# Graph attention: the search for tile ends in the node stage, and pick masks by VectorE

## The chip, the core and the metric

The kernel runs on one core of a Trainium2 chip. The metric is the device time of one execution in microseconds. TensorE, VectorE (DVE), ScalarE (ACT), GpSimd (POOL) and the DMA-issuing SyncE (SP) each run their own list of instructions in order, and they wait for each other by semaphores. The profile gives, for one profiled execution, the start and duration of each instruction and what ended the idle time before it.

## The reference

12500 nodes with 128 features, 212500 edges sorted by their end node `dst`, 8 heads of 16. Cut to what is computed:

```python
h = relu(layernorm(x))
q, v = h @ Wq.T + bq, h @ Wv.T + bv          # per node
k    = edge_attr @ Wk.T + bk                 # per edge
in_m, out_m, diag_m = (q[src]*k).sum(-1), (q[dst]*k).sum(-1), (q[src]*q[dst]).sum(-1)   # per edge and head
att  = edge_weight ** lam
score = (softmax_by_dst(in_m) + softmax_by_dst(out_m) + softmax_by_dst(diag_m)) * att
agg  = segment_sum(score[..., None] * v[dst], dst)
out  = x + leaky_relu(agg @ Wo.T + bo, 0.1)
```

As `v[dst]` is the same for all edges of a node, the kernel needs one score for each node and head: the sum over the node's edges, which lie side by side.

## The kernel before, in words

**Node stage** (`node_pass`). 98 tiles of 128 nodes in 14 steps of seven. VectorE takes the statistics, ACT normalises, TensorE turns the tile (L313) and projects it to q and v (L321), VectorE adds the biases (`take_qv`, L392), SP stores both tables. VectorE runs the steps in pairs (`pair`), with the statistics of later steps ahead of the takes. Between pair 0 and pair 1 it makes the per-edge masks and the attention weights. Beside this POOL and VectorE make `near`, for each edge five bfloat16 rows: the end node's offset `rel` from the first end node of its row of 128 edges, the square of `rel` in two parts, and ones. It goes to the table `near_tab`.

**Edge loop** (`edge_pass`). 104 units of 2048 edges, a unit in four groups of 512 (`NG`), four units unrolled (`QUAD`) in one loop body. For each group `n`:
- POOL gathers the four tiles of source rows of q from `q_tab` by the edges' `src` (L671). Its ring has eight groups; a place comes free when TensorE has turned that group (`qs_turned`).
- TensorE turns them (`turn`, into the only bank of `qs_ps`, after the products of the group before).
- The rows q[dst] of the group lie in a window of 128 nodes that SP loads (L643). TensorE computes (rel - node)^2 by two small matmuls of `near_sb` with a constant (`squares`, L731), ACT makes relu(1 - square), a mask of zeros and ones (`pick_mask`, L824), and TensorE picks the rows by a matmul of window and mask (`pick`, L756). ACT copies them (`take_qd`, L837).
- TensorE projects the edge features to keys (`keys`, L743), ACT adds the bias (`take_k`, L831).
- VectorE multiplies (`products`, L937 and L941), TensorE sums over each head (`sums_of_heads`, L720).

After each unit VectorE scans with maximum and sums (`running_max`, `running_sums`), TensorE turns the results (L777), ACT stores them to `state`. TensorE's order in a group is: turn(g), the turn of a finished unit's sums, squares(g+2), pick(g+1), keys(g+1), sums_of_heads(g-1). ACT's is: pick_mask(g+2), take_qd(g+1), take_k(g+1), then the unit's own work. ACT also counts once per unit, for one of 99 columns of nodes, how many of 1664 first end nodes of tiles lie below (`count_tiles`, L842).

**Join and tile search.** A unit's scans run along 128 edges; rows that are a node's continuation from the row before are mended after the loop (`join_ends`, `join_fix`, with one gathered and scattered block of `state`). To find each node's last edge, VectorE turns ACT's counts into tile numbers (`find_tiles`, two units before the end), POOL gathers those tiles of `dst_rows` in nine batches of eleven gathers (`batch`, L686), VectorE counts in each of them the edges up to the node (`count`, L1011 and L1015). The first two batches are issued once the units' buffers that they reuse are free, still in the loop; batch m waits for count m-2. `place` works out the row of `state` for each node in 20 small operations (L1076 to L1121).

**Out stage** (`out_pass`). 14 steps of seven tiles: POOL gathers each node's last state by `last_i`, VectorE makes the score, TensorE turns and projects, VectorE adds.

Each of the three passes is a block of its own: its engines all end before the next begins.

Of the kernel before, what the change touches and what calls it, by code (L numbers as in the profile page):

```python
# [67 lines left out]
def gnn_kernel(nc, x, idx, dst_rows, dst_prev, dst_first, tile_first, ea, dist, wqvT, bqv, wkT, bk, woT, bo, lam,  # L68
               ident_in, iota_in, square_in, heads_in, out):
    q_tab = nc.dram_tensor("q_tab", (NPAD + P, F), F32, kind="Internal").ap()  # L70
    near_tab = nc.dram_tensor("near_tab", (NSUP * SLOT, 5, WIDE * NG, T), BF16, kind="Internal").ap()
# [9 lines left out]
    with ExitStack() as ctx:  # L81
# [11 lines left out]
        square_sb = sb("square_sb", [5 * SLOT, SLOT, P], BF16)  # L93
        first_f = sb("first_f", [P, T])
        nid = sb("nid", [P, NCOL + 1])
        nidh = sb("nidh", [P, NCOL])
# [12 lines left out]
def node_pass(nc, env):  # L109
    ident, wk_sb, bk_col, heads, square_sb, first_f, nid, nidh = (env[k] for k in (  # L110
        "ident", "wk_sb", "bk_col", "heads", "square_sb", "first_f", "nid", "nidh"))
# [6 lines left out]
    with ExitStack() as ctx:  # L118
# [26 lines left out]
        first_i = sb("first_i", [P, T], I32)  # L145
# [11 lines left out]
        rel2_i = sb("rel2_i", [P, T], I32)  # L157
        rel2 = power
        high_i, low_i = dst_i[:, 0, :], dst_i[:, 1, :]
        near = sb("near", [P, 5, T], BF16)  # L160
# [6 lines left out]

        def by_chunk(tile):
            return tile[:, :].rearrange("p (c i) -> p c i", i=P)
# [17 lines left out]
        first_in = sem("first_in")  # L187
        step = sem("step")
        pool_step = sem("pool_step")
        pool_made = sem("pool_made")  # L190
        parts_ready = sem("parts_ready")
# [13 lines left out]
        def _(sp):  # L205
# [9 lines left out]

            load(0, 0)
# [8 lines left out]
            sp.dma_start(square_sb[:, :, :].rearrange("k s p -> k (s p)"), env["square_in"]).then_inc(consts, 16)  # L225
# [4 lines left out]
            sp.dma_start(first_i[:, :], dst_first[:, 0:T].to_broadcast([P, T])).then_inc(first_in, 16)  # L230
# [21 lines left out]
            sp.wait_ge(near_out, 16 * 5)  # L252
# [7 lines left out]
        def _(act):  # L260
# [41 lines left out]
            act.wait_ge(near_ready, 4)  # L302
# [5 lines left out]
        def _(pe):  # L308
# [14 lines left out]

            pe.wait_ge(consts, 16 * NLOAD)
            turn(0, 0)
            turn(1, 1)
# [9 lines left out]
        def _(pool):  # L336
            nc.gpsimd.memset(near[:, 3:5, :], 1.0).then_inc(near_ready, 1)
# [12 lines left out]
            nc.gpsimd.tensor_copy(near[:, 2, :], rel[:, :]).then_inc(near_ready, 1)  # L350
# [10 lines left out]
        def _(dve):  # L361
# [35 lines left out]
            def pair(w, ahead):  # L397

                for b in range(2):
# [993 lines left out]
```

## Time and profile before

| what | us |
|---|---|
| median of 3 runs | 3417.17 (3414.5 to 3417.69) |
| profiled execution | 3413.62 |
| its span, first to last instruction | 3411.8 |
| busy: TensorE, VectorE, ScalarE, GpSimd | 2258.2, 1484.7, 1307.1, 1828.0 |
| granted TensorE clock, mean | 0.783 of full speed |
| DMA, mean over the span | 479.00 MB, 140 GB/s |

An engine's busy time leaves out its waits. "Idle before" is the time an engine stood still ahead of the instructions of a row, and the name behind the arrow is what ended most of it: an instruction's result, a DMA, "issue" (nothing that the profile shows), or "remote" (a semaphore event that the profile gives to no instruction).

### The profile page before, as it was taken

Reading aid. Unit: us, or ns where it says so; the run is one execution under the profiler, and the core shown is the slowest. Engines: PE = TensorE matmul, PEld = TensorE weight load, DVE = VectorE, ACT = ScalarE, POOL = GpSimd, SP = SyncE. Lnnn points to the kernel's source line nnn. Section 1 sums busy time; section 2 is a strip of 40 time slices with the busy share of each in tenths; the row PEclk is TensorE's granted clock in tenths of the full one; section 3 lists DMA queues with packets and bytes.
Section 4 is the critical chain, followed back from the end, with each engine's and each line's share of the span. In section 5 each row is a group of like instructions: output and inputs, shape, how many; then the busy total and the mean of one; then the engine's idle time right before and its main releaser. Section 6 shows DMA issues by size and latency. Waiting matters only on the chain. (4 is left out here: it accounts for less than half of the span.)

```text
span 3411.8 us, 51273 instructions
## 1 busy us (share of the span) xinstructions
PE 2258.2 (66%) x14844; PEld 1195.4 (35%) x14844; DVE 1484.7 (44%) x2064; ACT 1307.1 (38%) x2539; POOL 1828.0 (54%) x1888
## 2 busy tenths in 40 slices
PE   4446777777676777777767767777777776753034
PEld 3223333333333333333333333333333333321033
DVE  6324444444444444444444444444444444434255
ACT  4324444344444444444444444444434444432000
POOL 2155555555555555555555555555555555554564
PEclk8778888788887878788878788887787878866555
DMA  5644444444444444554444445445454444431234
GB/s 192 188 140 144 146 143 142 144 142 145 144 146 143 149 142 149 154 148 146 141 144 146 147 142 152 147 147 155 133 153 145 141 144 142 143 89 55 59 105 140
DMA packets 282323, 479.00 MB, mean 140 GB/s; under 512 B 88003, under 2 KB 200525, under 8 KB 268862
## 3 DMA queue, kind: packets, MB, share of 16 engines
q1 hardware_dynamic: 205566, 290.54, 27.4%
q0 software_dynamic: 59616, 119.35, 14.2%
q10 hardware_dynamic: 16992, 67.77, 5.1%
q14 instruction: 134, 1.10, 0.1%
q8 instruction: 15, 0.25, 0.0%
HBM read 391.12 MB, written 86.28 MB: 140 GB/s over the span
## 5 line engine op out<-in xcount | busy, mean ns | idle before, releaser
L671 POOL DMA_INDIRECT qsrc<-q_tab,idx_sb x1664 | 1607.1, 966 | 1367.5 <-issue 456.3
L937 DVE SCALAR_TENSOR_TENSOR prod<-k_ps,bk_col,kq 128x512 f32<-128x512 f32 x416 | 311.4, 748 | 1601.4 <-ACT kq L831 666.4
L743 PE MATMUL k_ps<-ea_sb,wk_sb 128*128 128x512 f32 x832 | 587.7, 795 | 174.2 <-DVE prod L937 156.7
L756 PE MATMUL qd_ps<-onehot,window 64*128 64x128 f32 x6656 | 590.5, 327 | 106.7 <-issue 75.8
L756 PEld LDWEIGHTS qd_ps<-onehot,window 64*128 64x128 f32 x6656 | 497.9, 225 | 220.4 <-issue 182.1
L777 PE MATMUL t_ps<-ident,sums 128*128 128x128 f32 x936 | 202.7, 336 | 512.7 <-ACT rows L866 420.4
L941 DVE TENSOR_TENSOR prod<-qs_ps,kq 128x1024 f32<-128x1024 f32 x416 | 506.1, 1217 | 65.1 <-remote 40.7
L824 ACT ACTIVATE onehot<-sq_ps 128x512 f32<-128x512 f32 x416 | 247.8, 596 | 735.2 <-remote 435.9
L837 ACT COPY kq<-qd_ps 128x512 f32<-128x512 f32 x416 | 243.3, 585 | 734.2 <-remote 548.0
L720 PE MATMUL lg_ps<-prod,heads 128*32 128x384 f32 x3328 | 411.5, 571 | 0.7 <-DVE prod L941 0.7
L831 ACT ACTIVATE kq<-k_ps,bk_col 128x512 f32<-128x512 f32 x416 | 287.2, 690 | 199.6 <-PE k_ps L743 134.1
L777 PEld LDWEIGHTS t_ps<-ident,sums 128*128 128x128 f32 x936 | 126.9, 168 | 563.6 <-ACT rows L866 410.7
L766 PE MATMUL qs_ps<-ident,qsrc 128*128 128x128 f32 x1664 | 304.4, 307 | 30.1 <-issue 21.8
L766 PEld LDWEIGHTS qs_ps<-ident,qsrc 128*128 128x128 f32 x1664 | 193.4, 152 | 340.7 <-issue 319.6
L743 PEld LDWEIGHTS k_ps<-ea_sb,wk_sb 128*128 128x128 f32 x832 | 150.6, 227 | 245.7 <-DVE prod L937 120.6
L720 PEld LDWEIGHTS lg_ps<-prod,heads 128*32 128x32 f32 x3328 | 69.7, 115 | 407.6 <-issue 371.9
L731 PE MATMUL sq_ps<-near_sb,square_sb 10*128 10x256 bf16 x832 | 184.5, 305 | 41.9 <-DMA near_sb<-near_tab 31.3
L972 DVE TENSOR_TENSOR_SCAN sums<-max_ps,terms 128x387 f32<-128x387 f32 x208 | 189.0, 950 | 3.6
L842 ACT ACTIVATE sign_out<-first_f,nidh 128x1664 bf16<-128x1664 f32 x104 | 174.4, 1677 | 0.0
L866 ACT COPY rows<-t_ps 128x384 f32<-128x384 f32 x312 | 149.8, 480 | 6.1 <-PE t_ps L777 6.1
L1213 POOL DMA_INDIRECT st<-state,last_b x98 | 97.5, 995 | 72.8 <-DVE last_b L1268 46.0
L1223 PE MATMUL hT_ps<-ident,hv 128*128 128x128 f32 x98 | 24.2, 423 | 158.1 <-DVE hv L1287 152.8
(149 smaller groups left out, 1295.7 us busy)
## 6 DMA issues: line engine op xcount, KB each, us to landing
ea_sb<-in_ea SPq DMA_DIRECT2D x104, 1024.0 KB
window<-q_tab SPq DMA_DIRECT2D x1664, 64.0 KB
state<-rows ACTq DMA_DIRECT2D x104, 576.0 KB
pa_sb<-pa_tab SPq DMA_DIRECT2D x104, 258.0 KB
qsrc<-q_tab,idx_sb POOLq DMA_INDIRECT x1664
xs<-in_x SPq DMA_DIRECT2D x28, 448.0 KB, 4.0
q_tab<-qs SPq DMA_DIRECT2D x14, 448.0 KB, 2.5
v_tab<-vs SPq DMA_DIRECT2D x14, 448.0 KB, 3.4
```

The lines of the kernel that those rows point to most:

```text
L671: pool.indirect_dma_start(out=qsrc[:, r, j, :], out_offset=None, in_=q_tab, in_offset=bass.IndirectOffsetOnAxis(ap=idx_sb[:, q, g * GRP + ...
L720: t = nc.tensor.matmul(lg_ps[2 * SUP * j:2 * SUP * (j + 1), 0:A * P], heads[:, g, :], prod[:, m % 2, :, j * P:(j + 1) * P], start=g == 0, ...
L743: nc.tensor.matmul(k_ps[:, :], wk_sb[:, :], ea_sb[:, p, g * GRP * P:(g + 1) * GRP * P], start=True, stop=True).then_inc(k_ready, 1)
L756: t = nc.tensor.matmul(qd_ps[:, half, w_, :], window[k, r, w_, s, :], onehot[k, m % 2, at:at + P], start=s == 0, stop=s == SLOT - 1)
L766: t = nc.tensor.transpose(qs_ps[:, j * P:(j + 1) * P], qsrc[:, r, j, :], ident[:, :])
L777: t = nc.tensor.transpose(t_ps[:, a * P:(a + 1) * P], sums[:, b, k, a, 1:W1], ident[:, :])
L824: nc.scalar.activation(onehot[:, m % 2, :], sq_ps[:, :], ACT.Relu, bias=1.0, scale=-1.0).then_inc(onehot_ready, 1)
L831: nc.scalar.activation(kq[:, m % 2, 0, :], k_ps[:, :], ACT.Identity, bias=bk_col[:, 0:1]).then_inc(k_copied, 1)
L837: nc.scalar.copy(by_half(kq[:, m % 2, 1, :]), qd_ps[:, :, 0:WIDE, :]).then_inc(qd_copied, 1)
L937: nc.vector.scalar_tensor_tensor(out=prod[:, g % 2, 2, :], in0=k_ps[:, :], scalar=bk_col[:, 0:1], in1=kq[:, g % 2, 1, :], op0=ALU.add, op1 ...
L941: nc.vector.tensor_tensor(prod[:, g % 2, 0:2, :], qs_ps[:, :].unsqueeze(1).to_broadcast([P, 2, GRP * P]), kq[:, g % 2, :, :], ALU.mult).th ...
L972: s = nc.vector.tensor_tensor_scan(sums[:, b, k, :, :].rearrange("p a i -> p (a i)"), max_ps[:, :, :].rearrange("p a i -> p (a i)"), terms ...
```

## The change

**Tile search.** `count_tiles` and its sign trick go from ACT. In the node stage SP loads the 1664 first end nodes as 128 x 13 (`first_i`) and a ramp 0..127. VectorE splits each into row and column by five small operations and makes three sets of marks with compares (`mark_tiles`, ahead of the first statistics), TensorE sums them in one accumulation of 26 bfloat16 matmuls, VectorE takes the tile numbers (`take_tiles`). POOL issues the nine batches of gathers into a buffer of their own, VectorE's `count(w - 1)` stands behind `pair(w)` for w = 1 to 6, and the last three counts stand at the end. The loop over pairs on VectorE is unrolled for that. `place` runs ahead of the edge loop.

**Pick masks.** `near` now holds, in bfloat16, rel and rel - 1, made by two POOL operations. `near_sb` is a broadcast: for each unit two DMAs write the same 4 KB to 64 partitions each. VectorE's `pick_mask` compares it with a per-partition node number `node_col` in one `tensor_scalar` (bfloat16 in, float32 out) that also writes out a sum. It stands behind `products` of two groups before. The square matmuls, their PSUM bank and ACT's mask go.

**Turned sources.** `qs_ps` has two banks; TensorE's order in a group begins with turn(g+1), which waits for the products of two groups before.

The core of the diff:

```diff
 # SP, node stage: small loads first
+            sp.dma_start(first_i[:, :], dst_first.rearrange("o (p c) -> (o p) c", c=NCH)).then_inc(first_in, 16)
+            sp.dma_start(ramp[:, :], env["ramp_in"].to_broadcast([P, P])).then_inc(first_in, 16)
-            sp.dma_start(first_i[:, :], dst_first[:, 0:T].to_broadcast([P, T])).then_inc(first_in, 16)
-            sp.wait_ge(near_ready, 4)
-            for j in range(5):
-                sp.dma_start(near_tab[:, j, :, :], near[:, j, :]).then_inc(near_out, 16)
+            sp.wait_ge(near_ready, SLOT)
+            for a in range(NSUP * SLOT):
+                sp.dma_start(near_tab.rearrange("a c m s i -> a m c (s i)")[a], ...).then_inc(near_out, 16)
 # TensorE, node stage
+            pe.wait_ge(marks_ready, 4)
+            for c in range(NCH):
+                nc.tensor.matmul(tiles_ps, at_row[:, c, :], under_col[:, c, :], start=c == 0, stop=False)
+            for c in range(NCH):
+                m = nc.tensor.matmul(tiles_ps, over_row[:, c, :], ones[:, :], start=False, stop=c == NCH - 1)
+            m.then_inc(tiles_counted, 1)
             pe.wait_ge(consts, 16 * NLOAD)
             turn(0, 0)
+            pe.wait_ge(tiles_ready, 2)
             turn(1, 1)
 # POOL, node stage
+            def batch(m):
+                pool.wait_ge(tiles_ready, 2)
+                need(pool, rows_used, m - 1)
+                pool.sem_inc(pool_turns, 1)
+                for j in range(LB):
+                    pool.indirect_dma_start(out=rows_i[:, m % 2, j * P:(j + 1) * P], out_offset=None, in_=dst_rows,
+                                            in_offset=bass.IndirectOffsetOnAxis(
+                                                ap=tile_i[:, m * LB + j:m * LB + j + 1], axis=0)
+                                            ).then_inc(rows_in[m % 2], 16)
+            for j in range(SLOT):
+                nc.gpsimd.tensor_scalar(near[:, :, j, :], by_chunk(rel[:, :]), float(j), None, ALU.subtract).then_inc(near_ready, 1)
+            batch(0)
+            batch(1)
+            for m in range(2, NB):
+                batch(m)
 # VectorE, node stage
+            mark_tiles()
             node_stats(0, 0, 0)
+            take_tiles()
             node_stats(1, 0, 1)
-            with dve.Fori(1, NSTEP // 2 - 2) as w:
-                pair(w, 2)
-            pair(NSTEP // 2 - 2, 1)
-            pair(NSTEP // 2 - 1, -1)
+            for w in range(1, NSTEP // 2):
+                pair(w, min(2, 2 * (NSTEP // 2 - 1 - w) - 1))
+                count(w - 1)
...
+            for m in range(NSTEP // 2 - 1, NB):
+                count(m)
 # SP, edge loop
-                need(sp, squares_ready, NG * (u - QUAD + 1))
-                sp.dma_start(near_sb[:, q, :, :], near_v[...]).then_inc(near_in[q], 16)
+                need(sp, onehot_ready, NG * (u - QUAD + 1))
+                for half in range(SLOT):
+                    sp.dma_start(near_sb[half * KP:(half + 1) * KP, q, :, :].rearrange("p m i -> p (m i)"),
+                                 near_tab[...].to_broadcast([KP, WIDE * NG * SLOT * P])).then_inc(near_in[q], 16)
 # TensorE, edge loop
             def turn(h, q, m):
-                need(pe, prods_ready, n)
+                need(pe, prods_ready, n - 1)
-                    t = nc.tensor.transpose(qs_ps[:, j * P:(j + 1) * P], qsrc[:, r, j, :], ident[:, :])
+                    t = nc.tensor.transpose(qs_ps[:, m % 2, j * P:(j + 1) * P], qsrc[:, r, j, :], ident[:, :])
                 for g in range(NG):
-                    turn(h, q, g)
+                    if exists(h, q, g + 1):
+                        turn(h, q, g + 1)
...
-                    if exists(h, q, g + 2):
-                        squares(h, q, g + 2)
 # ACT, edge loop
-                    if exists(h, q, g + 2):
-                        pick_mask(h, q, g + 2)
...
-                    if g == 3:
-                        count_tiles(QUAD * h + q)
 # VectorE, edge loop
+            def pick_mask(h, q, m):
+                n = NG * (QUAD * h + q) + m
+                p, g = (q + m // NG) % QUAD, m % NG
+                if g == 0:
+                    dve.wait_ge(near_in[p], 16 * SLOT * (h + (q + m // NG) // QUAD + 1))
+                need(dve, qd_ready, n - 1)
+                nc.vector.tensor_scalar(onehot[:, m % 2, :].rearrange("p (w n) -> p w n", w=WIDE),
+                                        near_sb[:, p, :, :].rearrange("p (w g) n -> p g w n", g=NG)[:, g, :, :],
+                                        node_col[:, 0:1], None, ALU.is_equal, ALU.add, accum_out=picked[:, m % 2:m % 2 + 1]
+                                        ).then_inc(onehot_ready, 1)
                 for g in range(NG):
                     products(h, q, g)
+                    if exists(h, q, g + 2):
+                        pick_mask(h, q, g + 2)
 # POOL and VectorE behind the loop: no batches, no counts
-            pool.wait_ge(tiles_ready, 1)
-            for b in range(2):
-                pool.wait_ge(k_ready, NG * (NCOL - QUAD + 1 + b))
-                batch(b, b)
-            with pool.Fori(1, NB // 2) as m:
-                batch(2 * m, 0)
-                batch(2 * m + 1, 1)
...
-            for m in range(4):
-                count(m)
             join_ends()
-            for m in range(4, NB - 1):
-                count(m)
             join_fix()
-            count(NB - 1)
```

## Rows read from the trace of the kernel before

**Rows 1.** Table by stage: us, busy us of each engine, PEclk, DMA share, GB/s
```profile
0.00:141.70 141.70, 62.84 (x294) 51.95 (x294) 79.67 (x305) 61.51 (x131) 19.90 (x16) 0.85 0.62 204
...
1000.00:2000.00 1000.00, 736.27 (x4962) 376.17 (x4962) 443.27 (x542) 430.82 (x833) 563.15 (x578) 0.82 0.49 146
...
3101.50:3226.00 124.50, 3.52 (x14) 1.94 (x14) 39.42 (x67) 1.72 (x5) 82.27 (x86) 0.50 0.17 46
```

**Rows 2.** The page's costliest groups: busy us, mean ns, idle before and releaser
```profile
L671 POOL DMA_INDIRECT qsrc<-q_tab,idx_sb x1664 | 1607.1, 966 | 1367.5 <-issue 456.3
L937 DVE SCALAR_TENSOR_TENSOR prod<-k_ps,bk_col,kq 128x512 f32<-128x512 f32 x416 | 311.4, 748 | 1601.4 <-ACT kq L831 666.4
...
L824 ACT ACTIVATE onehot<-sq_ps 128x512 f32<-128x512 f32 x416 | 247.8, 596 | 735.2 <-remote 435.9
...
L731 PE MATMUL sq_ps<-near_sb,square_sb 10*128 10x256 bf16 x832 | 184.5, 305 | 41.9 <-DMA near_sb<-near_tab 31.3
...
L842 ACT ACTIVATE sign_out<-first_f,nidh 128x1664 bf16<-128x1664 f32 x104 | 174.4, 1677 | 0.0
```

**Rows 3.** Summary of waits, 300 to 2950 us: total us, times, longest
```profile
ACT kq L837 <- remote: 468.0, 107, 13.3
...
POOL qsrc L671 <- remote: 404.4, 164, 3.8
```

**Rows 4.** Timeline of the loop, 1525 to 1539 us: start, duration, operation, idle
```profile
1525.57 0.91 SPq L629 DMA_DIRECT2D near_sb<-near_tab  x1
...
1527.43 1.16 PE L756 MATMUL qd_ps<-onehot,window 64*128 64x128 f32 x16
...
1528.34 11.28 SPq L643 DMA_DIRECT2D window<-q_tab  x8
...
1534.36 0.95 POOL L671 DMA_INDIRECT qsrc<-q_tab,idx_sb  x1 [0.30 <-issue]
1537.06 0.59 ACT L837 COPY kq<-qd_ps 128x512 f32<-128x512 f32 x1 [7.99 <-remote]
...
1538.03 0.95 POOL L671 DMA_INDIRECT qsrc<-q_tab,idx_sb  x1 [2.73 <-remote]
```

**Rows 5.** Timeline, 3027 to 3089 us, where the loop ends
```profile
3027.77 0.98 POOL L686 DMA_INDIRECT ea_sb<-in_dst_rows,tile_b  x1 [0.81 <-POOL tile_b L682]
...
3054.82 0.95 POOL L686 DMA_INDIRECT ea_sb<-in_dst_rows,tile_b  x1 [0.30 <-issue]
3059.38 0.59 ACT L837 COPY kq<-qd_ps 128x512 f32<-128x512 f32 x1 [14.14 <-remote]
...
3076.28 0.73 DVE L937 SCALAR_TENSOR_TENSOR prod<-k_ps,bk_col,kq 128x512 f32<-128x512 f32 x1
...
3088.91 0.75 DVE L937 SCALAR_TENSOR_TENSOR prod<-k_ps,bk_col,kq 128x512 f32<-128x512 f32 x1 [2.03 <-PE lg_ps L720]
```

**Rows 6.** Timeline of the node stage
```profile
21.53 1.57 POOL L350 CAST near<-rel 128x1664 bf16<-128x1664 f32 x1
...
60.11 0.69 DVE L392 TENSOR_TENSOR qs<-qv_ps,bqv_sb 128x512 f32<-128x512 f32 x1 [3.29 <-PE qv_ps L321]
...
114.28 1.88 DVE L467 TENSOR_TENSOR pa<-power,same 128x1664 f32<-128x1664 f32 x1
```

**Rows 7.** Timeline of the tail
```profile
3109.62 0.82 PE L809 MATMUL k_ps<-ident,ends_rows 128*24 128x128 f32 x3 [5.66 <-DMA ends_rows<-state]
...
3142.21 0.54 DVE L1020 COPY window<-k_ps 24x384 f32<-24x384 f32 x1
...
3146.63 0.51 PE L815 MATMUL sq_ps<-ident,onehot 24*128 24x24 f32 x3 [35.77 <-DVE onehot L1046]
...
3200.14 1.63 DVE L1011 TENSOR_TENSOR prod<-ea_sb,nid 128x1408 f32<-128x1408 int32 x1 [12.01 <-DMA ea_sb<-in_dst_rows,tile_b]
3201.02 1.60 POOL L686 DMA_INDIRECT ea_sb<-in_dst_rows,tile_b  x1 [1.01 <-issue]
...
3225.40 0.21 DVE L1121 CAST last_i<-edge_f 128x98 int32<-128x98 f32 x1
```

More of the change, by code:

```diff
@@ L422, in _ @@
             dve.wait_ge(step, 3)
-            nc.vector.tensor_scalar(pen, by_chunk(same), -1.0, BIG, ALU.add, ALU.mult).then_inc(step, 1)
+            nc.vector.tensor_scalar(pen, by_chunk(same[:, :]), -1.0, BIG, ALU.add, ALU.mult).then_inc(step, 1)
             nc.vector.tensor_tensor(prev_f[:, :], dst_f[:, :], nfirst[:, 1:2].to_broadcast([P, T]), ALU.is_equal
@@ L489, in edge_pass @@
         idx_sb = sb("idx_sb", [P, QUAD, SUP], I32)
[L490 removed]
+        near_sb = sb("near_sb", [P, QUAD, WIDE * NG, SLOT * P], BF16)
+        picked = sb("picked", [P, 2])
         pa_sb = sb("pa_sb", [P, QUAD, A + 1, W1])
@@ L722, in sums_of_heads @@
                 t.then_inc(heads_summed, 1)
-            def squares(h, q, m):
-                n = NG * (QUAD * h + q) + m
-                p, g = (q + m // NG) % QUAD, m % NG
-                if g == 0:
-                    pe.wait_ge(near_in[p], 16 * (h + (q + m // NG) // QUAD + 1))
-                need(pe, onehot_ready, n)
-                for s in range(SLOT):
-                    t = nc.tensor.matmul(sq_ps[:, :].rearrange("p (w s i) -> p w s i", w=WIDE, i=P)[:, :, s, :],
-                                         square_sb[:, s, :],
-                                         near_sb[:, p, :, :].rearrange("k (w g) i -> k g w i", g=NG)[:, g, :, :],
-                                         start=True, stop=True)
-                t.then_inc(squares_ready, 1)
             def keys(h, q, m):
@@ L793, in unit @@
                         sums_of_heads(h, q, g - 1)
-            squares(0, 0, 0)
-            squares(0, 0, 1)
             keys(0, 0, 0)
             pick(0, 0, 0)
+            turn(0, 0, 0)
             over_units(pe, unit)
@@ L1121, in place @@
                 nc.vector.tensor_copy(last_i[:, m0 + 1:m1 + 1], at).then_inc(edge_step, 1)
+            nc.vector.scalar_tensor_tensor(out=last_f[:, :], in0=tile_f[:, :], scalar=float(P), in1=cnt[:, :],
+                                           op0=ALU.mult, op1=ALU.add).then_inc(step, 1)
+            dve.wait_ge(step, 1)
+            nc.vector.tensor_tensor(has[:, :], last_f[:, 1:NN], last_f[:, 0:NT], ALU.is_gt)
+            place(0, NT)
+            pick_mask(0, 0, 0)
+            pick_mask(0, 0, 1)
+            over_units(dve, unit)
+            running_max(NCOL - 1, QUAD - 1, NQUAD, 1)
+            running_sums(NCOL - 1, QUAD - 1, 1)
             nc.vector.tensor_copy(pens[:, 0, :], whole_pen[:, 0:1].to_broadcast([P, CH])).then_inc(pens_ready, 1)
@@ L1341 @@
     before = np.concatenate([np.full(1, -1, dst.dtype), dst[:-1]])
-    one, at = np.ones(P, np.int64), np.arange(P)
-    def squares_of(p):
-        blocks = np.zeros((SLOT, 5, SLOT, SLOT, KP), np.int64)
-        for half, s in itertools.product(range(SLOT), range(SLOT)):
-            n = SLOT * p + s
-            blocks[half, :, s, half, :] = [one[:KP], one[:KP], -2 * n, n * n // 256 * 256, n * n % 256]
-        return blocks.reshape(5 * SLOT, SLOT * P).astype(ml_dtypes.bfloat16)
+    at = np.arange(P)
     def by_unit(a):
```

191 lines of the change are left out of this document (80 added, 111 removed).

## The prediction

> **What bounds the kernel now.** I read the table by stage first [rows 1]. The span has four stages: the node stage to 141.7 us, the edge loop of 104 units to 3101.5 (the edge was put where VectorE's last scan ends), a tail to 3226 and the out stage. Only the out stage is left as it is. The tail is worth a look at once: for 124.5 us POOL is busy for 82 and TensorE for 3.5; it is the tile search, one batch of gathers after another.
>
> In the loop no engine is full: a unit takes (3101.5 - 141.7) / 104 = 28.5 us, a group of 512 edges 7.1. POOL's gathers are the largest demand, 0.97 us each with 0.30 between them [rows 2, 4], so four take 4.7 us and 16 some 20 of the 28.5. The summary of waits shows what fills the rest [rows 3]: ACT's take of the picked rows and POOL's next gathers wait long for "remote". The timeline tells what that is [rows 4]. TensorE ends its pick at 1528.59, but ACT, idle for 8 us, starts to copy its result at 1537.06. POOL ran gathers without a break until 1535.31. So **work that TensorE ends while POOL is gathering is told to the others only some 1.7 us after the last gather.** POOL in turn waits for TensorE's turn, to have a buffer. The two wait for each other once per group: 4.7 of gathers, then a pause of about 2.4 (7.1 less 4.7; the row shows 2.73). The end of the loop shows it from the other side [rows 5]. The first two search batches run there, 22 gathers from 3027.8 to 3055.8, and ACT is held 14 us, up to 3059.4; once POOL is quiet, three groups take 3088.91 - 3076.28 = 12.6 us, 4.2 each.
>
> **The tail.** The change takes all batches and counts out of it. What stays: the last store and the load of the ends, TensorE at 3109.6, the join (3142.2 to 3147.1 now), an estimated 2 us for some eleven small fixes, the scatter with some 3 to land [rows 7]. The load's 8 us, 1.3, 5, 2 and 3 make about 20 instead of 124.1 (to 3225.6): **-104**. place(), 22 operations in the 5.6 us before 3225.6, goes ahead of the loop. VectorE has nothing to do there until the first loads land and the first keys are projected, so I price it at nothing; 6 us if that cover were gone.
>
> **The end of the loop.** The 22 gathers no longer stand between POOL's last source gather and the last eight groups. At 4.2 us these need 34 from 3027, and the last products would start near 3061 instead of 3088.9 [rows 5]. I take **-25**, as TensorE comes back at a low clock.
>
> **The node stage.** Here the moved work comes back: 99 gathers, nine counts, five tiny operations and three compares, 26 small matmuls. VectorE and TensorE have room for the search itself (56% and 44% busy) [rows 1]; a compare of 1664 elements is priced by the product of that size, 1.88 us, and the three fall ahead of TensorE's first work. POOL can start when its two offset passes are done, after 21.5 + 2 x 1.57 = 25 us [rows 6]. If gathers cost only their own time, nine batches of 13.75 us with their counts end at about 166 (batch 2 waits for count 0, which stands behind pair 1, ending at 62 now): **+24**, the low bound. But the node pipeline hands TensorE's result to ACT and to VectorE at each step (a take waits 3.29 us for it even now), and a pair of steps takes (114.28 - 62.3) / 5 = 10.4 us [rows 6]. I apply what the batches did to the loop [rows 5]:
> - Batches 0 and 1 run from 25 to 53; TensorE is heard again at 54.5. Both takes of pair 0 end at 62, the block of edge masks behind them (five passes of 1.88 us and some 20 small ones, less two removed: 11) at 73, pair 1 at 83, count 0 at 87: a count is two operations of 1.63 [rows 7]. It frees a buffer, and batch 2 starts.
> - From there a batch and a pair take turns: 13.75 of gathers, 1.7 until TensorE is heard, 2.4 for the take that stood still, 3.3 for the count, 21 in all. Five turns lead to 192.
> - Batches 7 and 8 follow without a pair between them, 29.5 with the landing, and the last count, 3.3: 225, and 229 with the stage's end, instead of 141.7: **+87**. If pairs can't overlap a batch at all, a turn is 24.5 and it is +103, the high bound.
>
> I take +87, because the same gathers did it in the loop. The 16 stores of near_tab, the small loads for the marks and the broadcast load that goes lie beside this; SP is past its last store before the last counts are.
>
> **The loop, per group.** Off ACT: the mask, 0.60 us, and a quarter of the count of tiles, 1.68 [rows 2]. Off TensorE: the squares, 184.5 / 416 = 0.44, and a hand-over in each direction. On VectorE: the mask. Its operation isn't in the trace; I bound it by 0.35 (half of the 128x512 product below) and 0.95, and take 0.70, near that product's 0.75 [rows 2]. It stands behind the products, in front of the next unit's running maximum and sums, and of the next group's products if those are early; TensorE's pick two groups on waits for it. VectorE's demand goes from 3.2 to 3.9 us of 7.1, so it mostly fits into the hold. The turn is made a group earlier and no longer waits for the products just before it, so that POOL's buffer comes free sooner. SP issues one more load per unit, 0.91 us [rows 4], where eight of its window loads are spread over 11.28 us, so that it waits for buffers anyway; 0.5 MB more per unit is 18 GB/s on top of 146, with the DMA engines at 49% [rows 1]. A load that came late would hold VectorE; I price both at nothing, and at 0.9 per unit (94 us) if SP should be the last.
>
> What is this worth? POOL's pauses are 2.4 us per group, and the hand-over's own 1.7 of it can't go. The other 0.7 is what an earlier turn and shorter ACT work can take away: 416 x 0.7 = -290 at best. I take a third, **-100**, since part of it falls where TensorE runs at the lower clock or the products are late for the scans. On the other side, a mask fully in the chain is 416 x 0.70 = +290.
>
> The contention of VectorE and POOL is shown by one pair of rows: beside a compare of two SBUF operands a gather took 1.60 us, not 0.95 [rows 7]. The mask has one tensor operand and writes out an accumulator. The Trainium skill, "SBUF — State Buffer", section "Who interferes with whom", says that a tensor_scalar can lock the port that POOL shares, "not the form that also writes out its accumulator", and that two SBUF inputs contend. The 1.60 us agree with the latter; no run here shows the former. By it the mask would lengthen no gather; without that exception each mask could add its 0.70 to POOL, which is the +290 already named.
>
> **Sum.** 3413.6 (the profiled run, span 3411.8) - 104 - 25 + 87 - 100 = 3271.6. The median is 3.5 above that run: **3275**. The forecast's own range, by the bounds of the node stage and half of the loop's, is 3170 to 3390.
>
> **Rivals.**
> 1. Gathers do not hold the node stage: +24 instead of +87, 3212. For it: TensorE there serves far fewer results. Against: 14 us of hold beside the very same gathers [rows 5].
> 2. The loop settles at 4.7 + 1.7 = 6.4 per group: -290, 3085. For it: 4.2 us without gathers [rows 5].
> 3. The loop doesn't change, because POOL and TensorE go on waiting for each other: 3375.
> 4. **Slower.** The mask lands in the chain from the take over the products to the next keys, or on POOL. At 0.5 us per group it costs 208, and the time is 3583. It decides from (104 + 25 - 87) / 416 = 0.10 us per group on. For it: VectorE's scans already stand in that chain, and the stage moves nearly cancel. Against: 3 us of VectorE's 7.1 stay free.
>
> **Chances.** Forecast 0.45, rivals 1 to 4: 0.12, 0.11, 0.12, 0.20. Differences under 0.2% (7 us) can't be told from none; between rivals 3 and 4 I give that 0.04. Faster 0.76, slower 0.20. The range, 3090 to 3490, leaves out most of rival 2's lower half and the upper half of rival 4.
>
> **What would show it.** Right: a node stage of 210 to 245 us in which ACT or VectorE wait for "remote" while POOL gathers; 20 us of tail; units near 27.5 us with POOL's pauses under 2.4 and next to no wait for the mask. Wrong: node takes that go on beside gathers; gathers above 0.97 beside masks; keys waiting for products behind a mask; VectorE waiting for near_sb.

## The result, and the profile after

The changed kernel takes 3661.5 us (median of 9 runs, 3634.58 to 3679.16), the kernel before 3416.49 us beside it (10 runs): 1.0715 times as long, 95% interval 1.0684 to 1.0745. I had forecast 3275 with a range up to 3490. The profiled execution took 3659.55 us, its span is 3657.7, 245.9 more than before.

By stage (the loop begins with VectorE's first memset of the edge block and ends with its last scan; the figures of before are those behind [rows 1]):

| us | before | after | difference |
|---|---|---|---|
| node stage | 141.8 | 207.5 | +65.7 |
| edge loop | 2959.6 | 3240.6 | +281.0 |
| tail and out stage | 310.4 | 209.6 | -100.8 |

Two of three stages went as forecast in sign and roughly in size. The loop went 281 us the wrong way. The table by stage of the kernel after (columns as in [rows 1]):

```profile
0.00:207.50 207.50, 81.45 (x320) 66.13 (x320) 112.98 (x331) 61.40 (x131) 115.12 (x110) 0.75 0.51 161
...
1000.00:2000.00 1000.00, 587.19 (x4130) 308.95 (x4131) 472.33 (x738) 259.16 (x547) 496.71 (x520) 0.77 0.51 147
...
3448.00:3479.00 31.00, 3.53 (x14) 1.95 (x14) 5.49 (x28) 1.72 (x5) 1.94 (x2) 0.50 0.14 41
```

In the same 1000 us of loop TensorE is busy for 587 us instead of 736 and POOL for 497 instead of 563: both stand still more. The costliest groups of the page, to be read beside [rows 2] (busy us, mean ns, idle before):

```profile
L728 POOL DMA_INDIRECT qsrc<-q_tab,idx_sb x1664 | 1590.6, 956 | 1613.9 <-DMA idx_sb<-in_idx 624.2
L951 DVE SCALAR_TENSOR_TENSOR prod<-k_ps,bk_col,kq 128x512 f32<-128x512 f32 x416 | 310.1, 745 | 1688.9 <-ACT kq L846 964.9
L852 ACT COPY kq<-qd_ps 128x512 f32<-128x512 f32 x416 | 244.0, 586 | 2042.8 <-remote 1501.2
...
L941 DVE TENSOR_SCALAR_CACHE_REDUCE onehot<-near_sb,node_col 128x512 f32<-128x512 bf16 x416 | 305.9, 736 | 0.0
```

And the summary of waits over the whole span, beside [rows 3] (total us, times, longest):

```profile
ACT kq L852 <- remote: 1501.2, 125, 20.8
...
POOL qsrc L728 <- DMA idx_sb<-in_idx: 624.2, 80, 12.9
...
POOL qsrc L728 <- remote: 277.6, 86, 3.8
...
POOL qsrc L728 <- PE qs_ps L790: 246.2, 37, 11.0
```

POOL has a wait that it hardly had before: 624.2 us for `idx_sb`, the list of row numbers of the next unit. And ACT's wait for TensorE's picks, "remote", is 1501.2 us (548.0 before, over the span). Not all of that is loss: ACT's old mask, which had 435.9 us of such waits [rows 2], is gone, and a run below that is faster than before still has 1213.7. The mask itself waits for nothing. The timeline from one unit's first gather to the next one's shows how these belong together (start, duration, operation, idle before):

```profile
1823.43 27.12 SPq L700 DMA_DIRECT2D window<-q_tab  x16
...
1823.97 0.95 POOL L728 DMA_INDIRECT qsrc<-q_tab,idx_sb  x1 [8.28 <-DMA idx_sb<-in_idx]
...
1827.17 1.16 PE L780 MATMUL qd_ps<-onehot,window 64*128 64x128 f32 x16
...
1828.26 1.12 PE L767 MATMUL k_ps<-ea_sb,wk_sb 128*128 128x512 f32 x2
...
1837.76 0.95 POOL L728 DMA_INDIRECT qsrc<-q_tab,idx_sb  x1 [0.30 <-issue]
...
1841.22 0.59 ACT L852 COPY kq<-qd_ps 128x512 f32<-128x512 f32 x1 [14.59 <-remote]
...
1842.19 0.95 POOL L728 DMA_INDIRECT qsrc<-q_tab,idx_sb  x1 [3.48 <-remote]
...
1843.65 2.08 PE L780 MATMUL qd_ps<-onehot,window 64*128 64x128 f32 x16
...
1851.69 0.35 SPq L681 DMA_DIRECT2D idx_sb<-in_idx  x1
...
1855.37 0.95 POOL L728 DMA_INDIRECT qsrc<-q_tab,idx_sb  x1 [8.48 <-DMA idx_sb<-in_idx]
```

POOL is ahead of SP. It stands 8.28 us at the unit's edge, until the index load lands at 1823.97. By then three places of its ring have come free, so it gathers 12 tiles in a row, to 1838.71. TensorE ends a pick at 1828.33 and keys at 1829.4, but ACT, idle for 14.59 us, sees the pick at 1841.22. POOL gathers four more, and stands again, 8.48 us, as SP issues the next index load only at 1851.69, behind 16 window loads that are spread over 27.12 us. The unit shown takes 31.4 us (1823.97 to 1855.37).

It is the common pattern. If gathers less than 1.72 us apart count as one run, the loop after has 77 runs of 12 gathers and 86 of four among 182 (without its first 160 and last 80 us of gathers). The loop before has 162 runs of four and 88 of eight among 263.

The long stand also costs TensorE its clock. From its turn's end at 1830.76 it stood until 1842.82, and the granted clock (the third number from the end) is 0.50 behind that, 1.2 of 2.4 GHz. The pick at 1843.65 takes 2.08 us, the one at 1827.17 took 1.16.

```profile
1824.00:1830.00 6.00, 5.51 (x43) 2.31 (x42) 5.63 (x10) 1.97 (x5) 4.73 (x5) 1.00 0.95 276
...
1842.00:1848.00 6.00, 5.18 (x25) 2.99 (x29) 2.54 (x4) 1.58 (x4) 3.78 (x4) 0.50 0.34 91
```

### The profile page after: what moved, and what is told of

Its sections match the earlier page's. It is cut to its first block and busy times, and to the rows that moved or that the text cites. A ratio compares the mean times of both kernels' runs of the same rounds, so it can differ in the third digit from the quotient of the medians.

```text
span 3657.7 us, 49521 instructions
## 1 busy us (share of the span) xinstructions
PE 2057.0 (56%) x14038; PEld 1129.4 (31%) x14038; DVE 1746.6 (48%) x2901; ACT 913.3 (25%) x1915; POOL 1805.1 (49%) x1874
## 3 DMA queue, kind: packets, MB, share of 16 engines
q0 software_dynamic: 59616, 119.35, 12.9%
## 5 line engine op out<-in xcount | busy, mean ns | idle before, releaser
L728 POOL DMA_INDIRECT qsrc<-q_tab,idx_sb x1664 | 1590.6, 956 | 1613.9 <-DMA idx_sb<-in_idx 624.2
L852 ACT COPY kq<-qd_ps 128x512 f32<-128x512 f32 x416 | 244.0, 586 | 2042.8 <-remote 1501.2
L767 PE MATMUL k_ps<-ea_sb,wk_sb 128*128 128x512 f32 x832 | 568.3, 770 | 268.9 <-DVE prod L951 158.3
L801 PE MATMUL t_ps<-ident,sums 128*128 128x128 f32 x936 | 192.2, 322 | 873.7 <-ACT rows L875 747.5
L780 PE MATMUL qd_ps<-onehot,window 64*128 64x128 f32 x6656 | 577.5, 322 | 185.8 <-ACT kq L852 128.6
L757 PE MATMUL lg_ps<-prod,heads 128*32 128x384 f32 x3328 | 396.3, 551 | 1.5 <-DVE prod L955 1.5
L790 PE MATMUL qs_ps<-ident,qsrc 128*128 128x128 f32 x1664 | 293.8, 295 | 55.5 <-issue 54.7
L941 DVE TENSOR_SCALAR_CACHE_REDUCE onehot<-near_sb,node_col 128x512 f32<-128x512 bf16 x416 | 305.9, 736 | 0.0
L367 POOL DMA_INDIRECT rows_i<-in_dst_rows,tile_i x99 | 99.9, 1009 | 65.0 <-issue 65.0
L966 DVE TENSOR_TENSOR_SCAN max_ps<-pa_sb,terms 128x387 f32<-128x387 f32 x104 | 100.6, 968 | 0.7 <-ACT terms L860 0.7
L339 PE MATMUL qv_ps<-wqv_sb,hT 128*128 128x256 f32 x196 | 63.0, 489 | 23.9 <-DVE vs L464 23.9
```

The source lines that it names most:

```text
L728: pool.indirect_dma_start(out=qsrc[:, r, j, :], out_offset=None, in_=q_tab, in_offset=bass.IndirectOffsetOnAxis(ap=idx_sb[:, q, g * GRP + ...
L757: t = nc.tensor.matmul(lg_ps[2 * SUP * j:2 * SUP * (j + 1), 0:A * P], heads[:, g, :], prod[:, m % 2, :, j * P:(j + 1) * P], start=g == 0, ...
L767: nc.tensor.matmul(k_ps[:, :], wk_sb[:, :], ea_sb[:, p, g * GRP * P:(g + 1) * GRP * P], start=True, stop=True).then_inc(k_ready, 1)
L780: t = nc.tensor.matmul(qd_ps[:, half, w_, :], window[k, r, w_, s, :], onehot[k, m % 2, at:at + P], start=s == 0, stop=s == SLOT - 1)
L790: t = nc.tensor.transpose(qs_ps[:, m % 2, j * P:(j + 1) * P], qsrc[:, r, j, :], ident[:, :])
L801: t = nc.tensor.transpose(t_ps[:, a * P:(a + 1) * P], sums[:, b, k, a, 1:W1], ident[:, :])
```

## The experiments

Theory A: the turn is a group earlier, so POOL runs ahead until the index load stops it at the unit's edge, and then gathers 12 tiles without a break; TensorE's results are held that long. Theory B: VectorE's mask lengthens the chain from the picks to the next keys. Theory C: the broadcast loads delay SP or the index load. What each run measured, with the unit's mean (from the loop's start to the end of POOL's last source gather, by 104), and the rest of the loop behind that gather (node_one_gather, quarter_rows and half_gathers ran once; all columns but the first are of the profiled execution):

| run | median us | node stage | loop | unit | rest of loop |
|---|---|---|---|---|---|
| before | 3416.5 | 141.8 | 2959.6 | 27.74 | 74.6 |
| after | 3661.5 | 207.5 | 3240.6 | 30.73 | 44.6 |
| turn_back | 3288.0 | 208.0 | 2860.9 | 27.14 | 38.5 |
| idx_early | 3300.4 | 205.8 | 2889.7 | 27.33 | 47.1 |
| ring7 | 3301.2 | 209.7 | 2882.0 | 27.34 | 38.8 |
| turn_back_idx | 3284.9 | 206.7 | 2863.5 | 27.15 | 40.2 |
| turn_back_no_accum | 3292.4 | 206.2 | 2877.2 | 27.27 | 41.0 |
| act_count_back | 3278.5 | 207.9 | 2861.8 | 27.15 | 38.5 |
| ring_of_4 | 3277.4 | 206.8 | 2836.8 | 27.07 | 22.0 |
| node_order | 3284.0 | 199.7 | 2861.8 | 27.15 | 38.5 |
| node_one_gather | 3254.9 | 166.9 | 2876.2 | 27.29 | 38.5 |
| before_runs_of_12 | 4139.5 | 143.2 | 3681.7 | 34.67 | 75.6 |
| quarter_rows | 3405.0 | 140.8 | 2952.6 | 27.78 | 63.4 |
| half_gathers | 2589.9 | 146.2 | 2133.9 | 19.89 | 65.8 |

### The turn back at its old place

```diff
-                need(pe, prods_ready, n - 1)
+                need(pe, prods_ready, n)
...
-                    t = nc.tensor.transpose(qs_ps[:, m % 2, j * P:(j + 1) * P], qsrc[:, r, j, :], ident[:, :])
+                    t = nc.tensor.transpose(qs_ps[:, 0, j * P:(j + 1) * P], qsrc[:, r, j, :], ident[:, :])
...
-                    if exists(h, q, g + 1):
-                        turn(h, q, g + 1)
+                    turn(h, q, g)
...
-            turn(0, 0, 0)
...
-                                        qs_ps[:, g % 2, :].unsqueeze(1).to_broadcast([P, 2, GRP * P]),
+                                        qs_ps[:, 0, :].unsqueeze(1).to_broadcast([P, 2, GRP * P]),
```

> The changed kernel with the turn put back to its old place (turn(g) at the head of group g, one bank, behind the products of the group before). Masks on VectorE, broadcast offsets and the tile search in the node stage stay. Theory A (the earlier turn frees POOL's ring early, POOL then runs 12 gathers in a row behind a late index load, and TensorE's results are held for the whole run): the 12-gather runs go, POOL's wait for idx_sb falls from 624 us to under 100, and the loop comes back to 2960 us or below, so 3340 to 3400 in all. Theory B (VectorE's mask, 0.82 us a group with its accumulator read, stands in the chain): the loop stays near 3240 and the whole at 3640 to 3700. Theory C (the broadcast loads delay SP and its index load): the idx_sb wait stays at 500 or more, and the whole at 3600 or more.

Measured: 3288.0 us, 0.9621 times the kernel before (0.9578 to 0.9663). The whole is 52 us below the range that I gave for A. B and C fall as the cause of the loss: masks and broadcast loads are all still there. POOL's waits in this run:

```profile
POOL qsrc L728 <- remote: 454.5, 187, 3.4
...
POOL qsrc L728 <- DMA idx_sb<-in_idx: 78.0, 18, 10.9
```

The wait for the index is 78 us, below the 100 that A named, and a unit takes 27.14 us.

### The index load ahead of the window loads

```diff
             def unit(h, q):
                 u = QUAD * h + q
-                need(sp, qs_turned, NG * (u - QUAD + 1))
-                sp.dma_start(idx_sb[:, q, :], idx[bass.ds(u, 1), :, :]...).then_inc(idx_in[q], 16)
+                if not isinstance(u, int) or u + 1 < NCOL:
+                    load_idx(u + 1, (q + 1) % QUAD)
...
+            load_idx(0, 0)
             over_units(sp, unit)
```

> The changed kernel with one thing moved on SP: the index load of unit u+1 is issued at the head of unit u, ahead of that unit's 16 window loads. Theory A, with the late index load as the part of it that stops POOL at the unit's edge: POOL's wait for idx_sb falls from 624 us to under 60, the 12-gather runs break up into runs of 4, and the loop takes 2750 to 3000 us, the whole 3150 to 3420. If it is the early turn alone, whatever stops POOL afterwards: runs of 8 to 12 stay, the whole 3550 or more. Theory B: 3600 or more.

Measured: 3300.4 us, 0.9643 (0.9600 to 0.9686). The turn stays early and its two banks stay; one load is issued sooner, and the 361 us are back. The run takes away POOL's stop at the unit's edge and the long runs together; how the 361 us divide between the two it doesn't tell.

```profile
POOL qsrc L733 <- remote: 490.8, 197, 4.5
...
POOL qsrc L733 <- DMA idx_sb<-in_idx: 13.6, 2, 10.9
```

So the early turn does harm only together with the late index load. By itself it brings nothing: with the load early, the old turn (turn_back_idx, 3284.9) is no slower than the new one.

### A ring that is one group shorter

```diff
-                    need(pool, qs_turned, NG * u + g - RING + 1)
+                    need(pool, qs_turned, NG * u + g - RING + 2)
```

> The changed kernel with POOL's ring one group shorter: POOL waits for a turn that is one group later, which takes back the earlier release while TensorE keeps its new order. Theory A: POOL is again stopped by the turn and not by the index load, runs of 4 gathers return, the whole 3300 to 3450. Theory B: 3640 to 3700, as the mask stays. A third reading, that any ring gives the same loop: within 1% of the changed kernel.

Measured: 3301.2 us, 0.9661 (0.9616 to 0.9706). Holding POOL back by one group is as good, within the intervals, as putting TensorE's order back: the harm came by POOL's release, not by the order on TensorE.

### Long runs forced upon the kernel before

```diff
-                    need(pool, qs_turned, NG * u + g - RING + 1)
+                    need(pool, qs_turned, NG * u + max(g, 2) - RING + 1)
```

> The kernel before with one wait changed: ahead of a unit's first group POOL waits for the turns that free three places of its ring, so that it gathers 12 tiles in a row and then four. Masks, turn order, tile search stay as before. If it is the run of 12 gathers that costs the time (TensorE's results held for 15 us and more), the unit goes from 28.5 to 30 to 32.5 us as in the changed kernel, the whole to 3560 to 3820. If the length of a run means nothing, as POOL's gathers are the same in number: 3400 to 3480.

Measured: 4139.5 us, 1.2103 (1.2043 to 1.2162). That is more than I expected, since the loop settled in runs of 16 gathers, a whole unit, and not in 12 and 4. POOL's, ACT's and TensorE's timeline over such a run:

```profile
1804.58 0.94 POOL L671 DMA_INDIRECT qsrc<-q_tab,idx_sb  x1 [14.74 <-PE qs_ps L766]
...
1807.85 0.39 PE L731 MATMUL sq_ps<-near_sb,square_sb 10*128 10x256 bf16 x2
...
1808.17 1.16 PE L756 MATMUL qd_ps<-onehot,window 64*128 64x128 f32 x16
...
1821.88 0.60 ACT L824 ACTIVATE onehot<-sq_ps 128x512 f32<-128x512 f32 x1 [12.40 <-issue]
...
1823.31 0.94 POOL L671 DMA_INDIRECT qsrc<-q_tab,idx_sb  x1 [0.30 <-issue]
...
1827.59 0.59 ACT L837 COPY kq<-qd_ps 128x512 f32<-128x512 f32 x1 [5.11 <-remote]
...
1839.02 0.94 POOL L671 DMA_INDIRECT qsrc<-q_tab,idx_sb  x1 [14.76 <-PE qs_ps L766]
```

The gathers take 19.7 us, 1804.58 to 1824.25. TensorE ends its pick at 1809.33; ACT copies it at 1827.59. Then POOL stands for 14.76 us, while the rest of the unit is done. With no more gathers than before, runs of 16 and the stop that makes them cost 21%. The edit adds that stop itself: POOL waits for turns for 1457.3 us in all (329.3 before). So the run shows the hold without the change, but not its price apart from the stop.

Not every result waits for the last gather. The squares that end at 1808.24 reach ACT's mask at 1821.88, 13.6 us late and still ahead of the last gather (1823.31). What counts is where in a run a result ends, as the picks that end at least 1 us ahead of a run's end show. Of those in the run's first us, ACT copies all ahead of the last gather's end (77 of 77 in the kernel before, 20 of 20 in the kernel after). Of those 4 us or more into the run it copies most only behind it (68 of 92, and 63 of 68).

### Half of the gathers

```diff
-                    for j in range(GRP):
+                    for j in range(GRP // 2):
                         pool.indirect_dma_start(out=qsrc[:, r, j, :], ...
...
-                pe.wait_ge(q_in[r], 16 * GRP * (2 * h + w + 1))
+                pe.wait_ge(q_in[r], 16 * GRP // 2 * (2 * h + w + 1))
-                    t = nc.tensor.transpose(qs_ps[:, j * P:(j + 1) * P], qsrc[:, r, j, :], ident[:, :])
+                    t = nc.tensor.transpose(qs_ps[:, j * P:(j + 1) * P], qsrc[:, r, j % 2, :], ident[:, :])
```

> The kernel before with half of POOL's source gathers in the loop: two of four tiles of a group are gathered, and the turn uses each twice, so half of the source rows are left out of the computation. POOL's work per group falls from 4.7 to 2.2 us. If TensorE's results are held while POOL gathers, the group falls from 7.1 us to the 4.2 to 4.9 that the end of the loop shows without gathers: the loop takes 1750 to 2100 us and the whole 2200 to 2550. If the loop is bound by the chain of TensorE, ACT and VectorE or by SP, the loop stays above 2700 us and the whole above 3150.

Measured: 2589.9 us in one execution, 40 above the range that I gave for the hold and far below the 3150 of the rival. A group takes 2133.9 / 416 = 5.1 us, not 4.2 to 4.9. The loop of before is not bound by TensorE's chain or by SP. With half of the gathers POOL is ahead of SP here too, and waits 521.0 us for `idx_sb` (156.7 before, over the span). The run can't separate POOL's own time from the hold, as both fall; that the hold is there the timelines above show.

### A quarter of the bytes

```diff
-                            out=qsrc[:, r, j, :], out_offset=None, in_=q_tab,
+                            out=qsrc[:, r, j, 0:F // 4], out_offset=None, in_=q_tab.rearrange("n (a f) -> (n a) f", a=4),
...
+            nc.gpsimd.memset(qsrc[:, :, :, :], 0.0).then_inc(cleared, 1)
+            pool.wait_ge(cleared, 1)
             over_units(pool, unit)
```

> The kernel before with each source gather taking 32 of a row's 128 numbers, from another place of the table: the same 1664 gathers with as many rows, a quarter of their bytes; three quarters of each source row are left out of the computation. If TensorE's results are held by POOL's work for a gather, whatever its bytes, runs, pauses and the loop stay as they are: a unit at 27 to 28.5 us, the whole 3340 to 3430. If it is the bytes that move, the hold shrinks with them and the unit goes towards 20 to 24 us: 2550 to 2950.

Measured: 3405.0 us in one execution, and 27.78 us per unit against 27.74. The bytes play no part. Gathers and rows are as many as before, so it doesn't tell which of the two counts.

### Both mends

Turn at its old place, index load ahead of the window loads (both diffs above).

> The changed kernel with both mends: the turn at its old place and the index load of unit u+1 ahead of unit u's window loads. The turn at its old place alone left 78 us of POOL waiting for idx_sb. If these lie on the path they go: 3210 to 3270. If POOL only trades them for a wait for the turn: within 0.5% of 3288.

Measured: 3284.9 us, 0.9594 (0.9545 to 0.9643). The 78.0 us of waits for the index fell to 10.8, and POOL's waits for the turn rose from 249.6 to 306.2 us.

### The mask without its accumulator

```diff
-                                        node_col[:, 0:1], None, ALU.is_equal, ALU.add, accum_out=picked[:, m % 2:m % 2 + 1]
+                                        node_col[:, 0:1], None, ALU.is_equal
```

> The changed kernel with the turn at its old place and the mask's accumulator output left out; the mask itself is the same. If the plain form uses the port that POOL shares, the mask gets shorter (0.3 to 0.5 us instead of 0.74 and 0.08) and the gathers beside it longer: the mean gather of the loop goes from 0.95 to 1.05 us or more, POOL's busy time up by 100 to 200 us, the whole 3290 to 3450. If it doesn't, gathers stay at 0.95 and the whole is 3230 to 3290.

Measured: 3292.4 us, 0.9624 (0.9575 to 0.9674): no difference from turn_back that the intervals could tell. The groups of both runs, the one with the accumulator first:

```profile
L728 POOL DMA_INDIRECT qsrc<-q_tab,idx_sb x1664 | 1595.7, 959 | 1235.1 <-remote 454.5 <-issue 453.0 <-PE qs_ps L790 249.6
...
L939 DVE TENSOR_SCALAR_CACHE_REDUCE onehot<-near_sb,node_col 128x512 f32<-128x512 bf16 x416 | 305.9, 736 | 0.0
...
L939 DVE DVE_READ_ACCUMULATOR onehot<-near_sb,node_col 128x1 f32 x416 | 34.2, 82 | 0.0
```

```profile
L728 POOL DMA_INDIRECT qsrc<-q_tab,idx_sb x1664 | 1642.8, 987 | 1201.9 <-issue 453.8
...
L939 DVE TENSOR_SCALAR onehot<-near_sb,node_col 128x512 f32<-128x512 bf16 x416 | 211.7, 509 | 0.0
```

The mask falls from 0.736 and 0.082 to 0.509 us, and the mean gather rises from 0.959 to 0.987 (not to the 1.05 that I had named). A gather beside a mask and no other operation of VectorE shows where:

```profile
1541.50 0.48 DVE L939 TENSOR_SCALAR onehot<-near_sb,node_col 128x512 f32<-128x512 bf16 x1
...
1541.66 1.13 POOL L728 DMA_INDIRECT qsrc<-q_tab,idx_sb  x1 [0.30 <-issue]
...
1543.10 0.94 POOL L728 DMA_INDIRECT qsrc<-q_tab,idx_sb  x1 [0.30 <-issue]
```

Of the gathers that overlap a mask and none of VectorE's additions and products around the scans (`shifted`, `diffs`, `terms`), 50 of 348 take more than 1.1 us with the plain form, up to 1.21, and none of 461 with the accumulator. So the plain form does keep POOL waiting and the form with the accumulator doesn't, as the Trainium skill says ("SBUF — State Buffer", section "Who interferes with whom"). Neither form decided the time. The longest gathers, up to 1.66 us here and 1.62 with the accumulator, stand beside `shifted`, an addition between VectorE's scans, and say nothing on the mask.

### ACT's count given back

```diff
+            def count_tiles(u):
+                need(act, signs_ready, u)
+                nc.scalar.activation(sign_out[:, :], node_col[:, 0:1].to_broadcast([P, T]), ACT.Sign,
+                                     bias=nid[:, bass.ds(u, 1)], scale=-1.0,
+                                     accum_out=signs[:, bass.ds(u, 1)]).then_inc(signs_ready, 1)
...
+                    if g == 3:
+                        count_tiles(QUAD * h + q)
```

> The changed kernel with both mends, and ACT given back an operation of the size of the old count of tiles, 128x1664 once per unit at the old place; its result is not used. If ACT's relief is what made the steady part of the loop shorter (27.74 us per unit before, 27.15 with both mends), the unit goes back by most of that: 27.5 to 27.8, the whole 3320 to 3350. If ACT's work hides behind the hold, the unit stays within 0.1 of 27.15 and the whole at 3275 to 3300.

Measured: 3278.5 us, 0.9604 (0.9566 to 0.9641), and 27.15 us per unit, as without it. 1.67 us per unit on ACT are hidden altogether. What made the unit shorter than before (27.74) may then be the way from squares over ACT's mask to the pick, which is gone. That is what is left over, not something that a run shows.

### A ring of four

```diff
-                    need(pool, qs_turned, NG * u + g - RING + 1)
+                    need(pool, qs_turned, NG * u + g - RING + 5)
```

> The changed kernel with both mends, and POOL allowed to be only three groups ahead of the turn instead of seven, so that runs longer than four gathers need several turns at once and all but vanish. If the length of a run is what costs, 27.15 us per unit become 26 or less, the whole 3130 to 3230. If every run costs one hand-over of about 2 us of pause, more and shorter runs cost more: 28 to 29 us per unit, 3350 to 3480.

Measured: 3277.4 us, 0.9598 (0.9552 to 0.9644): neither of the two. The runs did not get shorter (still mostly four gathers, else eight), so this one doesn't tell what a shorter run is worth. It does show that POOL needs no lead of seven groups.

### One gather per batch in the node stage

```diff
-                for j in range(LB):
+                for j in range(1):
                     pool.indirect_dma_start(out=rows_i[:, m % 2, j * P:(j + 1) * P], ...
...
-                dve.wait_ge(rows_in[m % 2], 16 * LB * (m // 2 + 1))
+                dve.wait_ge(rows_in[m % 2], 16 * (m // 2 + 1))
-                nc.vector.tensor_tensor(le[:, :, :], rows_i[:, m % 2, :].rearrange("p (l i) -> p l i", i=P),
+                nc.vector.tensor_tensor(le[:, :, :], rows_i[:, m % 2, 0:P].unsqueeze(1).to_broadcast([P, LB, P]),
```

> The changed kernel with the turn at its old place, and in the node stage one gather per batch instead of eleven; the counts take the same operations on the one tile, so ten of eleven tiles are left out of the search. If the gathers' hold on TensorE's results makes the node stage long, it falls from 208 to 140 to 165 us, the whole to 3220 to 3250. If the marks, the counts and their place between the pairs make it long, it stays above 185.

Measured: 3254.9 us in one execution; the node stage takes 166.9 us instead of 208.0, 2 above the range that I gave (the whole 5 above). 41 of the 66 us by which the stage had grown are the gathers', their own time and the hold together; the other 25 are of the marks, the counts, the offset passes and the stores, and were not split.

### Batches ahead of the offset passes

```diff
+            batch(0)
             pool.wait_ge(dst_in, 32)
...
+            batch(1)
             for j in range(SLOT):
                 nc.gpsimd.tensor_scalar(near[:, :, j, :], by_chunk(rel[:, :]), float(j), None, ALU.subtract).then_inc(near_ready, 1)
-            batch(0)
-            batch(1)
```

> The changed kernel with both mends, and in the node stage POOL issues batch 0 ahead of its waits for the edges' end nodes and batch 1 ahead of the two offset passes, which then fill POOL's wait for the first count. The gathers start at 15 instead of 34 us. If the stage is set by the alternation of batches and pairs after the second batch, it ends 10 to 20 us sooner: 3265 to 3277. If VectorE's edge masks, which need POOL's casts, come later by a batch, this is eaten: 3280 to 3295.

Measured: 3284.0 us, 0.9619 (0.9575 to 0.9663). The stage ends 7.0 us sooner, at 199.7, less than the 10 to 20 expected, and the median does not show it.

## Why the prediction was wrong, step by step

**The views were read rightly in the main.** "Work that TensorE ends while POOL is gathering is told to the others only some 1.7 us after the last gather" holds for most of what ends some us into a run, and before_runs_of_12 shows it without the change; quarter_rows shows that it doesn't hang on the bytes. It is too strong for what ends in a run's first us. "Once per group" was wrong: in the kernel before, the runs of the steady loop are mostly of four and of eight gathers, with pauses of 2.82 us on the mean, 2.8 per unit and not four of 2.4. So POOL often took two groups in one go there already. The ceiling of 290 us would have been 2.8 x 104 x (2.82 - 1.7) = 326 by these rows; it is not what failed.

**The step that failed** is in the loop's part: "The turn is made a group earlier and no longer waits for the products just before it, so that POOL's buffer comes free sooner." I booked that as a gain out of POOL's 2.4 us of pause, -100. By the same mechanism it is a danger: places that come free sooner are worth nothing to POOL, which is held up elsewhere, but they let it gather more in one go, and TensorE's results are held for all of it. I had the row for that: 22 gathers that held ACT for 14 us [rows 5]. I used it for the node stage and not for the loop. The place where POOL would be held up, the index load, the prediction does not name: it asked only whether SP's loads would come late for VectorE, and priced that at nothing. In the trace of before POOL already waited for the index load 17 times in the steady loop, 41.5 us in all, by the same summary as [rows 3]; after, it does so in most units (80 times, 624.2 us). The kernel's waits tell why: with the groups counted through the loop, SP issues the index load of unit u behind window loads that wait for the pick of group 4u - 9, and POOL's first gather of the unit waits for the turn of group 4u - 8. In TensorE's old order that turn comes nearly two groups behind that pick, in the new one less than one. idx_early, which moves the load alone, bears this out.

Both sources that I named for the -100 gave nothing where they were tried. With the early turn and the early index load the unit takes 27.33 us, with the old turn 27.15; giving ACT's count back changes nothing (27.15). The steady loop became (30.73 - 27.74) x 104 = 311 us longer where I had -100.

**Rival 4 had the sign and a nearby time (3583), for the wrong reason.** It put the mask into the chain or onto POOL. turn_back keeps the mask and is 3.8% faster than before; POOL's gathers take 0.956 us on the mean in the changed kernel, masks and all. The mask takes 0.736 + 0.082 us, against 0.70 in the sum, and waits for nothing.

**The other terms, as measured.**
- The tail: -100.8 for -104, with the out stage. What is left is the load of the ends and the join, then the scatter. The out stage's first load is issued 8.5 us behind the scatter's end (3465.77 to 3474.22), where I had 3 for its landing:

```profile
3448.07 0.15 DVE L1121 COPY pens<-whole_pen 128x24 f32<-128x24 f32 x1
...
3457.67 0.55 DVE L1007 COPY window<-k_ps 24x384 f32<-24x384 f32 x1 [9.37 <-PE qd_ps L833]
...
3464.77 1.00 POOL L742 DMA_INDIRECT state<-fixed,fix_i  x1 [9.06 <-DVE fixed L1054]
...
3474.22 0.35 SPq L1186 DMA_DIRECT2D wo_sb<-in_woT  x1
...
3479.39 0.24 DVE L1254 COPY last_b<-last_i 128x7 int32<-128x7 int32 x2 [14.90 <-DMA bo_sb<-in_bo]
```

- The end of the loop: 74.6 - 44.6 = -30 for -25; 38.5 us in turn_back.
- The node stage: +65.7 for +87. The turn-taking of batches and pairs is as worked out; each batch waits for the count behind a pair, each pair's second take for the end of a batch:

```profile
73.46 0.95 POOL L367 DMA_INDIRECT rows_i<-in_dst_rows,tile_i  x1 [8.33 <-issue]
...
89.06 0.69 DVE L464 TENSOR_TENSOR qs<-qv_ps,bqv_sb 128x512 f32<-128x512 f32 x1 [9.46 <-remote]
...
95.25 0.95 POOL L367 DMA_INDIRECT rows_i<-in_dst_rows,tile_i  x1 [8.34 <-issue]
...
116.34 0.95 POOL L367 DMA_INDIRECT rows_i<-in_dst_rows,tile_i  x1 [7.62 <-issue]
...
136.94 0.95 POOL L367 DMA_INDIRECT rows_i<-in_dst_rows,tile_i  x1 [7.14 <-issue]
```

  The batches start 21.8, 21.1 and 20.6 us apart, for the 21. The way there was mis-sized. The offset passes took 4.4 us each, not 1.57, so the gathers began at 34 and not at 25; by then pair 0 had its results, and the block of edge masks ran beside the first batches instead of behind them. Count 0 starts at 69.4 instead of 83.
- place() ahead of the loop: 207.5 to 213.5, and the first products follow only at 229.94, after 15.07 us of idle time. The first group's second product starts 25.3 us after the loop's start, 25.7 before; nothing, as forecast.

With the turn at its old place the forecast would have stood at 3275 beside a measured 3288, but partly by luck: the loop gives 62 + 36 us where I had 125, without the earlier turn on which the -100 partly rested, and the node stage costs 21 less.

## What to carry to other kernels

When an engine's results are held while another engine issues gathers, ask of each edit not only whether a buffer comes free sooner, but what the waiting engine then does in one go: here the hold grew with the length of the run. An engine that is let further ahead meets the next thing that stops it, here a small load that is issued behind 16 others on the same queue; put such loads ahead of the others before you lengthen the lead. Keep from this change the masks on VectorE and the search in the node stage, with the old turn or the early index load: 3277 to 3300 us, 3.6 to 4.1% faster than before. These two parts were measured together only.

## What the runs showed of the hardware that I had not expected

- TensorE's results that end some us into an unbroken run of POOL's indirect gathers mostly reach the other engines only behind the last gather (68 of 92 picks that end 4 us or more into a run before, 63 of 68 after). Those of the run's first us are in time (77 of 77, 20 of 20). A pick waits 8.5 us in a run of eight [rows 4], 12.9 in a run of 12 (1828.33 to 1841.22) and 18.3 in a run of 16 (1809.33 to 1827.59). A quarter of the bytes per row changes nothing (27.78 and 27.74 us per unit). What in the chip holds them the runs don't show.
- A loop of engines that wait for each other can settle in more than one pattern: runs of four and eight, of 12 and four, or of 16, at 27 to 28, 31 and 35 us per unit with the same gathers. One wait decided which (ring7 against the changed kernel, before_runs_of_12 against the kernel before).
- A comparing `tensor_scalar` from bfloat16 to float32 over 128x512 takes 0.736 + 0.082 us with its accumulator and 0.509 without, and only the latter lengthens a gather beside it, by up to 0.3 us (0.94 to 1.21).
